# First attention of a vision tower: score products over 32 rows instead of 128

**Profile.** The page is one execution under the profiler, slowest core; times in us unless marked ns, Lnnn a source line. Parts: engine busy times, 40 slices in busy tenths (PEclk is TensorE's granted clock), DMA queues, the critical chain, the costliest instruction groups (busy, mean ns, idle before and its releaser), DMA issues.

```text
span 473.0 us, 6572 instructions
## 1 busy us (share of the span) xinstructions
PE 388.0 (82%) x2018; PEld 304.5 (64%) x2018; DVE 216.2 (46%) x618; ACT 150.8 (32%) x463; POOL 197.1 (42%) x201
## 2 busy tenths in 40 slices
PE   8199988688999999999999930276159999999990
PEld 7158765355777777777777720254159999999980
DVE  1778995863466665444444316765601111011012
ACT  1149982522222222222222220162014232332310
POOL 0140000017777777777777520000155555555210
PEclk9589997989999999999999985596559999999996
DMA  8999959305999999998222138000298999999604
GB/s 234 376 300 259 269 139 276 124 9 140 283 296 291 312 309 296 300 295 253 80 79 71 42 122 343 0 0 2 69 379 330 360 325 325 305 325 331 221 1 134
DMA packets 38623, 101.78 MB, mean 215 GB/s; under 512 B 7332, under 2 KB 14242, under 8 KB 34237
## 3 DMA queue, kind: packets, MB, share of 16 engines
q1 hardware_dynamic: 24048, 50.67, 35.7%
q0 software_dynamic: 12240, 47.66, 30.5%
q10 hardware_dynamic: 2300, 3.03, 1.9%
HBM read 90.17 MB, written 16.25 MB: 225 GB/s over the span
## 4 chain that ended last, share of the span: by engine, by line
PE 70%; DVE 14%; DMA 7%; ACT 4%; issue 3%; ACTq 1%; SPq 0%; POOL 0%; DVEq 0%; POOLq 0%
PE bank L830 18%; PE bank L956 12%; PE bank L847 12%; PE bank L966 11%; PE bank L839 3%; PE bank L820 3%; DVE pool L1083 3%; DVE h L1246 2%; PE bank L680 2%; PE bank L717 2%; DMA rel_sb<-rel 2%; PE bank L652 2%; DMA wall<-y 1%; DVE stats L995 1%; DMA pool<-rows,tok 1%
## 5 line engine op out<-in xcount | busy, mean ns | idle before, releaser
L422 POOL DMA_INDIRECT xg<-rows,tok x64 | 64.7, 1011 | 94.5 <-DVE tok L1173 75.3
L830 PE MATMUL bank<-wall,pool 128*128 128x384 f32 x256 | 93.3, 487 | 0.0
L427 POOL DMA_INDIRECT y<-yb,row x64 | 64.9, 1014 | 26.1 <-issue 15.6
L847 PE MATMUL bank<-wall,hidT_bvec 96*128 96x256 f32 x256 | 65.9, 379 | 0.5 <-ACT hidT_bvec L598 0.5
L847 PEld LDWEIGHTS bank<-wall,hidT_bvec 96*128 96x128 f32 x256 | 48.4, 189 | 21.0 <-ACT hidT_bvec L598 0.7
L956 PE MATMUL bank<-pool,wall 128*128 128x128 f32 x480 | 58.7, 283 | 0.0
L956 PEld LDWEIGHTS bank<-pool,wall 128*128 128x128 f32 x480 | 57.6, 200 | 0.1
L1199 DVE TENSOR_TENSOR pool<-bank,pool 128x192 f32<-128x192 f32 x64 | 22.9, 358 | 73.1 <-ACT pool L592 73.1
L639 ACT ACTIVATE pool<-bank,b1j 128x128 f32<-128x128 f32 x120 | 34.3, 368 | 66.1 <-PE bank L956 66.0
L830 PEld LDWEIGHTS bank<-wall,pool 128*128 128x128 f32 x256 | 43.6, 190 | 17.2 <-issue 0.2
L966 PE MATMUL bank<-wall,pool 128*128 128x256 f32 x240 | 54.1, 379 | 0.0
(11 more groups left out here) (201 smaller groups left out, 505.0 us busy)
## 6 DMA issues: line engine op xcount, KB each, us to landing
wall<-gate_up SPq DMA_DIRECT2D x64, 384.0 KB, 5.3
wall<-down SPq DMA_DIRECT2D x64, 192.0 KB, 9.7
y<-pool SPq DMA_DIRECT2D x1, 4096.0 KB, 19.3
pool<-y SPq DMA_DIRECT2D x2, 1024.0 KB, 9.9
rows<-a ACTq DMA_DIRECT2D x2, 512.0 KB, 5.8
xg<-rows,tok POOLq DMA_INDIRECT x64, 6.6
y<-yb,row POOLq DMA_INDIRECT x64, 6.5
pool<-b ACTq DMA_DIRECT2D x1, 1024.0 KB, 4.9
```

Of the source, the lines that this page charges most:

```text
L422: pool_e.indirect_dma_start(xg[:, e % XG, :], None, rows0, bass.IndirectOffsetOnAxis(tok0[:, e:e + 1], 0), bounds_check=T - 1, oob_is_err= ...
L427: pool_e.indirect_dma_start(y0, bass.IndirectOffsetOnAxis(row0[:, e:e + 1], 0), yb[:, e % YB, :], None, bounds_check=T * K0 - 1, oob_is_er ...
L830: ins = nc.tensor.matmul(ps[e % 2][:, 0:2 * F0], xTs[:, e % 2, k, :], ring_gu[u][:, k * 2 * F0:(k + 1) * 2 * F0], start=(k == 0), stop=(k ...
L847: ins = nc.tensor.matmul(ps[4 + e % 2][:, 0:D], hidT[:, e % 2, tile(k)], ring_dn[e % SLOTS][:, k * D:(k + 1) * D], start=(k == 0), stop=(k ...
```

**Old kernel.**

| what | us |
|---|---|
| median of 3 runs | 474.1 (470.0 to 474.96) |
| the profiled execution | 474.86 |
| its span | 473.0 |
| TensorE busy | 388.0 (82%) |
| VectorE busy | 216.2 (46%) |
| ScalarE busy | 150.8 (32%) |
| GpSimd busy | 197.1 (42%) |

**Computes.**

```python
h = n_heads                                   # 16 heads of 16 features
x_proj = (x @ w_in.T + b_in).reshape(b, l, h, -1)
q, k, v = jnp.split(x_proj, 3, axis=-1)
att = jnp.einsum('blhd,bmhd->blmh', q, k) * scale
att = jax.nn.softmax(att, axis=2)
opt = jnp.einsum('blmh,blhd->blhd', att, v).reshape(b, l, d)
return opt @ w_out.T + b_out
```

**Patch.** Two heads share 32 rows, and a matmul may take 32 rows that begin at a multiple of 32. So each block needs only two masked copies: one that keeps the even heads and one that keeps the odd heads. A score matmul takes the 32 rows of its pair of both operands. The copies fall from sixteen to four. ScalarE now makes both copies of block 1 ahead of the second key block, as it did with the first two of eight.

```diff
-    c[:, C_HEAD:C_HEAD + 8] = p // HD == np.arange(8)[None, :]
+    c[:, C_HEAD:C_HEAD + 2] = p // HD % 2 == np.arange(2)[None, :]
...
-        q_one = wall[:, FREE_SLOTS * SLOT:FREE_SLOTS * SLOT + HEADS * T].rearrange("p (h t) -> p h t", h=HEADS)
+        q_one = wall[:, FREE_SLOTS * SLOT:FREE_SLOTS * SLOT + 4 * T].rearrange("p (c h t) -> p c h t", c=KD, h=2)
...
-            for hd in range(8):
-                if hd == 2:
-                    key_block(1)
-                nc.scalar.activation(q_one[:, 8 + hd, :], ps[1][:, :], ACT.Identity,
-                                     scale=con[:, C_HEAD + hd:C_HEAD + hd + 1],
-                                     bias=bq_one[:, 1, hd:hd + 1]).then_inc(q1_ready, 1)
+            for par in range(2):
+                nc.scalar.activation(q_one[:, 1, par, :], ps[1][:, :], ACT.Identity,
+                                     scale=con[:, C_HEAD + par:C_HEAD + par + 1],
+                                     bias=bq_one[:, 1, par:par + 1]).then_inc(q1_ready, 1)
+            key_block(1)
...
-                    pe.wait_ge((q0_ready, q1_ready)[i], 8)
+                    pe.wait_ge((q0_ready, q1_ready)[i], 2)
...
-                    pe.wait_ge((q0_ready, q1_ready)[c], hd + 2)
+                    pe.wait_ge((q0_ready, q1_ready)[c], 2)
...
+                rows = slice(hd * HD, (hd + 2) * HD)
                 for par in range(2):
-                    ins = nc.tensor.matmul(ps[bank][:, par * SEQ:(par + 1) * SEQ], q_one[:, 8 * c + hd + par, tile(i)],
-                                           kT[:, c, keys], start=True, stop=True)
+                    ins = nc.tensor.matmul(ps[bank][:, par * SEQ:(par + 1) * SEQ], q_one[rows, c, par, tile(i)],
+                                           kT[rows, c, keys], start=True, stop=True)
...
-            for hd in range(8):
-                one_head(hd)
+            for par in range(2):
+                V.tensor_scalar(q_one[:, 0, par, :], ps[0][:, :], con[:, C_HEAD + par:C_HEAD + par + 1],
+                                bq_one[:, 0, par:par + 1], ALU.mult, ALU.add).then_inc(q0_ready, 1)
```

More of the change, by code:

```diff
@@ L65 @@
 C_HEAD = C_LOW1 + CB
-C_128J = C_HEAD + 8
+C_128J = C_HEAD + 2
 C_ENDS = C_128J + 16
@@ L151, in vit_tower @@
         bqk0 = sb("bqk0", [P, 4])
-        bq_one = sb("bq_one", [P, KD, 8])
+        bq_one = sb("bq_one", [P, KD, 2])
         wqk_sb = sb("wqk_sb", [P, KD * ZQK])
@@ L1041, in _ @@
             for c in range(KD):
-                ins = V.tensor_scalar(bq_one[:, c, :], con[:, C_HEAD:C_HEAD + 8], bqk0[:, c:c + 1], None, ALU.mult)
+                ins = V.tensor_scalar(bq_one[:, c, :], con[:, C_HEAD:C_HEAD + 2], bqk0[:, c:c + 1], None, ALU.mult)
             ins.then_inc(qcol_ready, 1)
@@ L1045, in _ @@
             dve.wait_ge(q_mm, 1)
-            def one_head(hd):
-                V.tensor_scalar(q_one[:, hd, :], ps[0][:, :], con[:, C_HEAD + hd:C_HEAD + hd + 1],
-                                bq_one[:, 0, hd:hd + 1], ALU.mult, ALU.add).then_inc(q0_ready, 1)
-            for hd in range(8):
-                one_head(hd)
+            for par in range(2):
+                V.tensor_scalar(q_one[:, 0, par, :], ps[0][:, :], con[:, C_HEAD + par:C_HEAD + par + 1],
+                                bq_one[:, 0, par:par + 1], ALU.mult, ALU.add).then_inc(q0_ready, 1)
             dve.wait_ge(bias_mm, 1)
```

**Outcome.** The edit cost 4.0% of the run time.

The change makes the kernel slower: median 491.0 us (488.23 to 495.37, four runs) against 472.8 us of before (470.0 to 474.96, four runs). The ratio is 1.040, 95% interval 1.035 to 1.046. The profiled execution of after has a span of 487.7 us against 473.0, and a mean granted clock of 0.854 against 0.897. These two executions lie 14.7 us apart, the two medians 18.2; the traces account for the 14.7.

The account below looks back on a forecast made before the run. The prediction took TensorE to bound the attention's start until 44.7 us, then VectorE's maxima. Its terms summed to 0 to 0.9 us gained of 474.1, so 473.5 us, range 469.5 to 480.

Parts of the forecast that it names:

- the price of a score record: Attention's score matmuls: each record over 32 rows still takes the 0.226 us of before, with 256 columns unchanged.
- the next step: Attention from 44.7 us on: VectorE's maxima set the pace, busy 8.05 of 8.5 us, with TensorE and ScalarE close behind.
- the loss of the clock: Whole score stretch at half clock: some 34 us more, 508 us; slower by over 1% had chance 0.20 in all.
- other way to be slower: Score matmuls: weight loads no longer hidden, 0.06 us more on each of 128 records, about 7 us, 481 us.
- the overlap: First tile's scores: records of pairs taking other rows may overlap a neighbour, four times 0.22 us, 0.9 us gained.
- the copies: Start of attention: twelve copies of q removed, VectorE's 4.4 us and ScalarE's 4.12 us; exponentials about 4 us earlier, end gains nothing.
- The rival: From the experiments, not the prediction: the clock falls only because TensorE waits between shorter scores; no chance given.

**Why the prediction was wrong.**

The prediction was 473.5 us, with 469.5 to 480 as its range and 0.68 for a change within 1%. The kernel took 491.0 us.

**The main cause.** Score matmuls over 32 rows do not keep TensorE's clock. It is granted in full (1.00, 2.4 GHz) only until just before 48 us, then at half (0.50, 1.2 GHz) until 92 us, although TensorE is busy without a pause from 49.2 to 80 us. At half clock TensorE bounds the attention: a later tile takes 13.8 us of it in place of 8.5 us of VectorE. Half of 13.8, 6.9 us, is an estimate for the same tile at full clock, and it would lie under VectorE's 8.5. So the matmuls after the attention start 13.6 us later (88.43 against 74.86), of 14.7 us by which the span grew. With the 32 rows alone and all sixteen copies the kernel took 492.1 us (one run); with the four copies alone and 128-row matmuls 474.4 us, the ratio to before 1.004. Adding 12 matmuls of 512 columns over 128 rows to the changed kernel held the clock at 1.00 through the attention in the profiled run and gave 484.5 to 485.9 us in three of four runs (522.5 in the fourth, which has no trace); with the same 12 over 32 rows the clock fell, and the one run took 507.6 us. The code of those two differs only in the rows that the extra matmuls take.

**The step that failed** is the price of a score record, "I expect the 0.226 us a record of before", with the clock of before behind it. The step reasoned that fewer rows shorten no stream of columns. That holds between records over the same rows: they start 0.216 us apart in the trace of after at full clock. The same records over 128 rows take 0.86 / 4 = 0.215 us, so the weight loads stayed hidden as well. It left out that the clock depends on what the array is given. And with the clock went the next step, that VectorE sets the pace from 44.7 us on: from 49.2 us TensorE did. After the change a record takes 7.46 / 24 = 0.31 us where pairs follow each other, and 3.71 / 8 = 0.46 us in the two pairs between the turn and the projection of the tile before.

**Half right: the loss of the clock was named, but mis-sized and held unlikely.** The prediction gave, as the other side, half clock for the whole stretch, some 34 us, 508 us. The clock held through the first tile, where the matmuls for the values, over 128 rows, alternate with the scores, and through most of the second tile's scores, until 47.8 us. And at half clock the scores of neighbouring pairs overlap. What was left is some 5.4 us in each of the two tile-long steps after 49.2 us and 2.5 us in the shorter one after them (8.3 against 5.8), 13.2 of the 13.6 us. The range ended at 480 us and did not reach this path, though its chance of slower was 0.20. The prediction's other way to be slower, 0.06 us more for each of the 128 records, comes to 7.7 us and not the 7 it gave; it did not happen, as records over the same rows kept their 0.216 us at full clock.

**Right in kind, wrong in size: the overlap.** The prediction gave the overlap of neighbours that take different rows 0.9 us in the first tile. It is real and larger: the first 20 records took 3.00 us against 4.51, since where the rows change the records of two pairs run side by side, starting 0.11 us apart; whole pairs overlap, and not one record each time. But it was paid back. Each switch between a score over 32 rows and a value matmul over 128 rows costs about 0.2 us: groups of four records take 1.06 us in place of 0.86. Eight such groups follow each other, 8 x 0.2 = 1.6 us lost for 1.5 won, and the first tile lasted 11.5 us both times. The Trainium skill, page "TensorEngine Tiling (Array Packing)", section "Key Properties", says that changing the tiling mode drains TensorE; the 0.20 us a switch agree with it. The Trainium skill, page "TensorE: Matmul & The Clock Gate", section "Why this matters for your kernels", says that one matmul over 32 rows takes as long as one over 128 and that the gain is in running several at once; 0.216 us within the same rows and 0.11 us across them agree.

**Right: the copies.** They lie off the chain. VectorE's copies had ended at 33.3 us before, when TensorE's scores had only begun. ScalarE's first exponential came at 35.59 us after the change and at 38.65 before, 3.1 us earlier where the prediction gave about 4, and with the four copies alone this lead had no effect on the time that shows. With twelve copies taken out and nothing else changed the time moved by 0.4% (interval 0 to 0.8%), toward slower if at all.

**What pauses do.** The rival, that the clock fell because shorter scores leave TensorE waiting, is half true. In a kernel with 128-row scores cut to half their columns, TensorE was busy 1.34 of 3.00 us and the clock did go to 0.50, but 128-row work brought it back 3.4 us later; it fell again near 66 us, and the kernel took 472.7 us all the same. With 32 rows it fell without any pause, in the kernel with the extra 32-row matmuls, and never came back while scores ran. In the changed kernel itself the clock fell at 47.8 us, just as a pause began, after TensorE had been busy since its first score, so that pause is hardly the cause. One thing stays open. With the 32 rows alone and sixteen copies the clock fell at 40.4 us already, after a pause of only 0.41 us and although value matmuls over 128 rows stood between the scores. How much of each kind of work is needed to hold the clock, these runs do not show.

**What to carry to other kernels.**

Before a float32 matmul of a warm, TensorE-dense stage is cut to fewer rows, price the stage at half the clock too: here the stage's tile went from 8.5 to 13.8 us, and nothing was gained elsewhere to set against it. Masked copies that fill the array with zeros look like waste, but they were off the chain, and multiplying by 128 rows kept the clock. If few-row work cannot be avoided, some 128-row work between it can hold the clock (12 extra matmuls took the changed kernel from 491.0 to about 485.8 us in three of four runs), but not in every case (one run with value matmuls between the scores lost it at 40.4 us), and each switch cost 0.2 us, so fewer and longer groups lose less to switches; whether the clock holds with them was not tried.

**What was not expected of the hardware.**

- A TensorE that is busy all the time can lose its full clock and be kept at half: with 32-row scores, the extra 32-row matmuls and no pause it fell at about 45.8 us and stayed at 0.50 until the attention had ended, to between 110 and 112 us. The Trainium skill, page "TensorE: Matmul & The Clock Gate", Part 1, says the gate follows how busy TensorE has been; by busy time alone this run would have kept the full clock, so here the measurement decides: the rows in use count too.
- Score matmuls over 64 rows, with eight copies, lie between: full clock to about 61 us, then half, and a median of 485.7 us. Its runs spread from 481.95 to 488.83 us.
- A switch between 32-row and 128-row work costs TensorE about 0.2 us at full clock (1.06 against 0.86 us for four records).
- Matmuls over different 32 rows overlapped even at half clock: 24 records in 7.46 us (0.31 us each), where those over the same rows started 0.43 us apart.
